# Moving the context, normed-row and query-weight buffers of a cross-attention kernel within on-chip memory

### Which function is being tuned?

```python
def reference(x, ctx, ...):                       # x, ctx: (16, 128, 256)
    # layer 0: attention over channels, query and key depth 16
    q = einsum('bcn,dc->bnd', x, Wq) + bq;  k = einsum('bcn,dc->bdn', ctx, Wk) + bk
    v = einsum('bcn,dc->bdn', ctx, Wv) + bv
    x = einsum('bcm,bnm->bcn', v, softmax(q @ k, axis=2)) + x
    # two layers of cross attention to the same ctx, 16 heads of 128
    for i in (1, 2):
        h = layer_norm(x)
        q, k, v = h @ wq + bq, ctx @ wk + bk, ctx @ wv + bv      # 256 -> 2048
        k, v = append(k, bias_k), append(v, bias_v)              # one more position
        x = x + softmax(q k^T / sqrt(128)) v @ wo + bo
    # MLP with a hidden size of 1024
    h = layer_norm(x)
    return x + gelu(h @ w_fc1 + b_fc1) @ w_fc2 + b_fc2
```

### What was edited?

The unused buffers ahead of the query weights (320 bytes) and of the output weights (192 bytes) go. Each context part is declared with 32 more elements (128 bytes) and begins 4 elements (16 bytes) into its buffer. The unused buffer ahead of the normed rows goes from 320 to 256 bytes, that ahead of the attention results `cTs` from 416 to 352 bytes. Counted from the key weights:

| buffer | before, modulo 512 | after, modulo 512 |
|---|---|---|
| query weights | 320 | 0 |
| value weights, before they and after | 0 | 0 |
| output weights | 0 | 0 |
| context parts, hi and lo | 192 and 192 | 208 and 336 |
| normed rows, hi and lo | 0 and 0 | 192 and 192 |

Everything declared between the normed rows and `cTs` (queries, keys, values, probabilities among them) moves by 192 bytes modulo 512, `cTs` by 128.

```diff
@@ -191,15 +191,14 @@
         raw = sb("raw", [P, RAW, PIECE])
         W = {}
         for kind, n in SLOTS.items():
-            shift(f"w{kind}", {"q": 320, "o": 192}.get(kind, 0))
             W[kind] = hi_lo(f"w{kind}", [P, n, PIECE])
         bvd = sb("bv_less_bias_v", [P, ROWS, HG * K])
         bq_scaled = sb("bq_scaled", [P, SETS, HG])
         bvd_dram = nc.dram_tensor("bv_less_bias_v_rows", (COPIES, SETS, HG * K), f32).ap()
 
         shift("ctxT", 64)
-        ctxT = hi_lo("ctxT", [P, C, R])
-        shift("hT", 320)
+        ctxT = [t[:, 4:4 + C * R].rearrange("p (c r) -> p c r", c=C) for t in hi_lo("ctxT", [P, C * R + 32])]
+        shift("hT", 256)
         hT = hi_lo("hT", [P, C, R])
         ln_t = sb("ln_t", [P, B, C, P])
         xn = sb("xn", [P, B, D])
@@ -215,7 +214,7 @@
         prob = sb("prob", [P, 2, HG, TS])
         pT = sb("pT", [P, 2, GC])
         cT = sb("cT", [P, 2, GC])
-        shift("cTs", 416)
+        shift("cTs", 352)
         cTs = hi_lo("cTs", [P, 2, GC])
         zeros = cT[:, 0, 0:P]
         nmax, rsum, rinv = sb("nmax", [P, 2, 2, 2]), sb("rsum", [P, 2, HG]), sb("rinv", [P, 2, HG])
```

### Where does the old version spend its time?

How to read it: one execution, slowest core, us unless ns; L and a number is a source line. 1 busy time by engine, 2 the same in 40 slices (tenths; PEclk the granted TensorE clock), 3 DMA queues, 4 the chain that set the end, 5 groups by cost and what they waited for, 6 DMA issues and landing times.

```text
span 155.8 us, 3270 instructions; the slowest of 8 cores (154.8 to 155.8 us)
## 1 busy us (share of the span) xinstructions
PE 151.6 (97%) x1176; PEld 144.8 (93%) x1176; DVE 107.5 (69%) x203; ACT 97.3 (62%) x250; POOL 74.9 (48%) x66
## 2 busy tenths in 40 slices
PE   7999999999999999999999999999999999999993
PEld 7778999999899998989999999999989999999992
DVE  0185779575566875899984693553788797757981
ACT  3289779366696788895274074369986793615430
POOL 1233844988559371729814310478992223301700
PEclk9999999999999999999999999999999999999999
DMA  5899979889368579978996034034000004400001
GB/s 124 198 333 316 319 146 284 284 271 284 113 165 229 152 107 269 254 203 208 322 222 170 0 139 137 0 137 135 6 0 0 0 4 90 179 4 2 0 0 67
DMA packets 8023, 22.87 MB, mean 147 GB/s; under 512 B 832, under 2 KB 2368, under 8 KB 7880
## 3 DMA queue, kind: packets, MB, share of 16 engines
q1 hardware_dynamic: 7464, 22.15, 50.3%
q10 hardware_dynamic: 544, 0.52, 1.3%
HBM read 22.15 MB, written 0.52 MB: 146 GB/s over the span
## 4 chain that ended last, share of the span: by engine, by line
PE 90%; DMA 5%; POOL 1%; ACT 1%; SPq 1%; issue 0%; DVE 0%
PE bank L438 28%; PE bank L591 14%; PE bank L426 14%; PE bank L557 9%; PE bank L581 9%; DMA raw<-w_all 5%; PE bank L618 5%; PE bank L568 4%; PE bank L626 4%; PE bank L532 1%; PE bank L539 1%; POOL wk_lo L301 1%; ACT wk_hi L655 0%; ACT qT L690 0%; PE bank L524 0%
## 5 line engine op out<-in xcount | busy, mean ns | idle before, releaser
L709 ACT ACTIVATE prob<-bank,nmax 128x129 f32<-128x129 f32 x64 | 22.7, 376 | 10.0 <-DVE nmax L837 8.5
L405 POOL TENSOR_TENSOR prob<-prob,rinv 128x512 f32<-128x512 f32 x16 | 17.8, 1118 | 22.8 <-DVE rinv L844 22.8
L301 POOL TENSOR_TENSOR wq_lo<-raw,wq_hi 128x1024 fp32r<-128x1024 f32 x6 | 14.3, 2385 | 11.5 <-ACT wq_hi L655 11.5
L301 POOL TENSOR_TENSOR wk_lo<-raw,wk_hi 128x1024 fp32r<-128x1024 f32 (+1 forms) x5 | 11.1, 2218 | 13.4 <-ACT wk_hi L655 13.4
L557 PE MATMUL bank<-kT,qT 128*128 128x129 f32 x128 | 16.9, 275 | 0.0
L581 PE MATMUL bank<-pT,v 128*128 128x128 f32 x128 | 16.9, 275 | 0.0
L301 POOL TENSOR_TENSOR wv_lo<-raw,wv_hi 128x1024 fp32r<-128x1024 f32 x6 | 14.3, 2386 | 4.4 <-ACT wv_hi L655 4.4
L837 DVE TENSOR_REDUCE nmax<-bank 128x2 f32<-128x258 f32 x32 | 12.8, 420 | 5.0 <-PE bank L557 4.7
L829 DVE SCALAR_TENSOR_TENSOR qT<-bank,bq_scaled 128x512 f32<-128x512 f32 x16 | 11.0, 686 | 7.5 <-PE bank L438 7.5
L581 PEld LDWEIGHTS bank<-pT,v 128*128 128x128 f32 x128 | 15.8, 191 | 0.2
L557 PEld LDWEIGHTS bank<-kT,qT 128*128 128x128 f32 x128 | 15.8, 191 | 0.2
(11 more groups left out here) (103 smaller groups left out, 382.4 us busy)
## 6 DMA issues: line engine op xcount, KB each, us to landing
raw<-w_all SPq DMA_DIRECT2D x33, 512.0 KB, 7.3
bv_less_bias_v<-bv_less_bias_v_rows SPq DMA_DIRECT2D x8, 256.0 KB, 7.0
v<-fc_in SPq DMA_DIRECT2D x1, 1024.0 KB, 5.0
raw<-w_all SPq DMA_DIRECT2D x2, 256.0 KB, 8.0
bo_rows<-bo_all SPq DMA_DIRECT2D x1, 384.0 KB, 6.9
cin<-ctx_in ACTq DMA_DIRECT2D x1, 256.0 KB, 3.6
x<-x_in ACTq DMA_DIRECT2D x1, 256.0 KB, 5.5
bv_less_bias_v_rows<-v SPq DMA_DIRECT2D x1, 256.0 KB
```

Source lines behind the costliest of these rows:

```text
L301: eng.tensor_tensor(w_lo, src, w_hi.bitcast(f32), ALU.subtract).then_inc(lo_count((kind, n))[0], 1)
L405: pool.tensor_tensor(prob[:, u % 2, :, 0:P], prob[:, u % 2, :, 0:P], rinv[:, u % 2, :].unsqueeze(2).to_broadcast([P, HG, P]), ALU.mult).th ...
L709: last = act.activation(prob[:, u % 2, h, :], score_ps[half][:, j * TS:(j + 1) * TS], ACT.Exp, bias=nmax[:, u % 2, half, j:j + 1], accum_o ...
```

### How fast was the old version?

| what | value |
|---|---|
| median of 3 runs | 157.26 us (157.23 to 157.72) |
| the profiled execution, its own time | 157.56 us |
| its span, slowest core | 155.8 us |
| spans of the 8 cores | 154.8 to 155.8 us |
| TensorE busy, matmul / weight load | 151.6 us (97%) / 144.8 us (93%) |
| VectorE / ScalarE / GpSimd busy | 107.5 / 97.3 / 74.9 us |
| mean granted TensorE clock | 0.997 to 1.000 |

### What was expected?

The prediction took TensorE to bound the kernel, with 90% of the span. From 157.26 us it took 0.3 us off the 44 us of key and value projections, everything else summing to zero: 156.95 us, range 156.1 to 158.0 us.

### What happened to the run time?

The edit hardly moved the run time (+0.44%).

The changed kernel takes 158.15 us (median of 8 runs, 157.82 to 158.72) against 157.26 us: 1.0044 times the time before, with a 95% interval of 1.0027 to 1.0061. It is slower, by 0.7 us by that ratio and by 0.9 us between the medians.

What follows compares the result with a forecast made beforehand.

Steps and rivals of the forecast that it cites:

- the likeliest case a small gain: Whole kernel: faster, chance 0.40, against 0.36 for within 0.3% and 0.24 for slower.
- TensorE sets the time, and only the interval between products can move: Whole kernel: TensorE has 90% of the span; with instructions unchanged, only the interval between products can change.
- The new distance takes 0.7% off 44 us of key and value products, 0.3 us: Key and value projections, 21.8 and 22.2 us: context parts' new distance from the weights saves 0.3 us.
- Query products keep their distance and gain nothing: Query projections: normed rows and query weights both move by 192 bytes, so no change was expected.
- Output products and the last layer sum to zero: Output products keep their distance modulo 128, the last layer is a small item; everything outside keys and values sums to zero.
- The other side: starts off a multiple of 32 bytes cost an access each, 158.1 us: Context reads in key and value projections: an extra access each, 2% of 44 us or 0.9 us; slower had chance 0.24.

### Why was the prediction wrong?

The prediction was 156.95 us with the likeliest case a small gain; measured was 158.15 us, 1.0044 times before (1.0027 to 1.0061). Interval below is the time from the start of one product to the start of the next, as the mean of 8 cores at full clock. The main cause is the new place of the context parts, 80 instead of 64 bytes behind the key weights modulo 128. With it alone the kernel was 1.0053 times before (1.0003 to 1.0103), and its steady part, from the third key step to the last matmul, grew by 0.51 us, where the whole change added 0.48 us. With it alone taken back, the changed kernel was 0.9966 times before (0.9932 to 1.0001), and its steady part was 0.04 us shorter than before. The other moves, a loss of 0.29 us in the output projections and of 0.09 in the last layer and a gain of 0.47 in the query projections, nearly cancel.

**TensorE sets the time, and only the interval between products can move.** Right. It held 90% of the chain before and 91% after, and scores, transposes, values, norms and the last layer's first product together differ by 0.01 us of 41.4.

**The new distance takes 0.7% off 44 us of key and value products, 0.3 us.** This step failed, in its sign: keys and values lost 0.55 us of their steady part. It had no row behind its direction; it read 118 against 114 ns between two stages as a cost of place that could be gained back. But before the change a key product takes one of two rhythms, 113 to 114 or 117 to 118 ns from start to start, and the core whose chain was read had the better one in the step read. The same 48 key products on the same buffers, in the same execution before the change, on core 4 and then on core 2:

```profile
16.97 5.46 PE bank L438 x48
```

```profile
16.53 5.66 PE bank L438 x48
```

Over 8 cores the keys had 115.4 ns before, so the better rhythm everywhere would have gained 2 ns a product. With the context at its new place no core finds a steady rhythm: one key step after the change runs at 119, 117, 120, 124, 118, 119, 121, 113 ns and on. From the third key step on, behind the first four intervals of each step, 35% have 120 ns or more; before the change, and with the context alone put back, none has. The keys' interval is 118.2 ns on average, and the keys lose 0.46 us; the values go from 230.0 to 231.7 ns and lose 0.09. The timeline shows it in groups of four (start us, us): before, the groups start 0.45 us apart, after, 0.47 to 0.48.

```profile
18.18 0.62 PE L438 MATMUL bank<-ctxT_hi,wk_hi 128*128 128x256 f32 x4
18.63 0.62 PE L438 MATMUL bank<-ctxT_lo,wk_hi 128*128 128x256 f32 x4
19.09 0.62 PE L438 MATMUL bank<-ctxT_hi,wk_lo 128*128 128x256 f32 x4
```

```profile
17.94 0.64 PE L437 MATMUL bank<-ctxT_hi,wk_hi 128*128 128x256 f32 x4
18.42 0.64 PE L437 MATMUL bank<-ctxT_lo,wk_hi 128*128 128x256 f32 x4
18.89 0.64 PE L437 MATMUL bank<-ctxT_hi,wk_lo 128*128 128x256 f32 x4
```

**Query products keep their distance and gain nothing.** Wrong. Normed rows and query weights both moved by 320 bytes, 192 modulo 512, so their distance stayed exactly as it was, and yet the interval fell from 116.7 to 114.2 ns, 0.47 us in all. With normed rows, query weights and the buffers between moved alone, it was 114.0 ns. Equal distance isn't equal cost. How much of it is the new place is open, since the interval also fell to 115.0 and 114.9 ns in two kernels in which neither operand of the queries moved.

**Output products and the last layer sum to zero.** Wrong. Outputs kept their distance modulo 128, but `cTs` moved by 128 modulo 512, and they went from 115.3 to 117.1 ns, +0.29 us. They had 117.4 and 116.7 ns in two executions with the context put back, and 116.1 with `cTs` back as well, so the cause of their loss stays open. The last layer's second product takes its weights from the query weights' buffer, which moved; it went from 117.6 to 119.8 ns, +0.09 us, and had 119.7 or 119.8 in each kernel with the query weights moved and 117.5 or 117.6 in each without.

**The other side: starts off a multiple of 32 bytes cost an access each, 158.1 us.** The time was right by luck and the mechanism wrong. With key weights and context both moved by -16 bytes, so off that multiple at the old distance, the keys had 114.8 ns, and under 1% of the intervals 120 ns or more. With the context alone moved by +16 bytes they had 118.4 ns, and 25%. So it is not the start off the multiple that costs. Whether it is the distance or the context's own place (slow at 208 bytes modulo 512, counted from where the key weights stood before the change, not at 176 or 192) was not separated.

Why the place counts is argued and not shown: the load of the next product's weights runs under the rows of the product before (weight loads are busy 93% of the span beside matmuls at 97%), so two reads run side by side through a whole step, and how they meet in memory may settle into a short rhythm or a long one. That their distance alone decides does not fit the queries. The Trainium skill, "TensorE: Matmul & The Clock Gate", section "Step-by-step: what each phase is for", says that TensorE has two independent read ports, so that the next weights load without taking read bandwidth from the running matmul. These runs show a cost of placement beside that, and no run shows whether it is a conflict of the two reads: same instructions, same clock, 118.3 against 115.4 ns with nothing moved but the context. The same page, section "Wait — 56ns, not 53.3ns?", gives N / 2.4 GHz plus about 2.5 ns from start to start; an estimate from it for 256 columns is 109.2 ns, and the shorter rhythm that held in these traces for 256 columns, 113 to 114 ns, lies above it.

Open remains what carries a rhythm from one step to the next. Queries went from 116.7 to 115.0 ns when only the context moved, by 16 bytes, and to 116.2 when the lo part moved 128 bytes more. In the first of these the slower keys and values were nearly paid back, with a ratio of 0.9992 (0.9961 to 1.0022). So a stage's interval depends on more than its own buffers; how a step is entered, which picks one of two rhythms 4 ns apart, is a guess that no run tested. Of the 0.69 us that the ratio gives, the steady part accounts for 0.48; the rest lies in the start of the kernel or within the interval (0.42 to 0.96 us) and was not told apart.

### What carries over to other kernels?

In this kernel, which TensorE fills with products of 256 columns, where the operands lie was worth up to 2.5% of a product's mean interval (keys 115.4 to 118.3 ns, queries 116.7 to 114.2). No arithmetic on distances modulo 128 or 512 forecast it here, so a placement has to be measured, each stage for itself. Judge it by start-to-start intervals over all cores, since one core can hold the good rhythm by chance. And move one buffer at a time: here a 0.47 us gain in the queries was hidden under the losses of other stages.

### What did the runs show of the hardware?

- Matmuls of 256 columns with a weight load each settle, on the same buffers, into one of two intervals, 113 to 114 ns or 117 to 118 ns, and keep it over many steps; the choice differs between the cores of one execution (5.46 or 5.66 us for 48).
- Moving one operand by 16 bytes and nothing else can leave no steady interval (113 to 124 ns, mean 118.4). With the query weights' and value weights' buffers both at 0 modulo 512 the last layer had a steady 120 ns (117.6 on average before).
- Products of 128 or 129 columns, whose two operands stayed or moved by the same number of bytes, kept their interval: scores, the products of probabilities with values and the last layer's first product had 111 to 112 ns before and after, and with the context alone moved or put back.
